# Block one's self-attention: dividing the output of each pair by its softmax denominators instead of dividing the weights

## What was changed

The exponentials go to TensorE undivided. Beside the output, TensorE multiplies the turned exponentials with `mask_pair`, a matrix of zeros and ones that sums, for each output channel, the weights of that channel's head; the sums land in the same PSUM bank, in 112 columns next to the output's. VectorE inverts these 128x112 sums, multiplies the output by them, and then adds the bias. The sum over the keys, the reciprocal of 128x16 and the multiplication of the 128x896 weights, with their buffers `total` and `pr`, are gone. ScalarE waits for the transposes of pair n - 3, instead of the weights of that pair, before it writes `e` again.

```diff
--- before.py
+++ after.py
@@ -427,17 +427,16 @@
         top = sb("top", [128, H])
         shifted = sb("shifted", [128, HQ])
         e = pair("e", [128, HQ])
-        total, inv = sb("total", [128, H]), sb("inv", [128, H])
-        pr = pair("pr", [128, HQ])
+        inv, out = sb("inv", [128, KK]), sb("out", [128, KK])
         pt = pair("pt", [KK, HALF, 128])
         sp_ = ps("sp", [128, 4, BANK])
         tp = ps("tp", [128, 2, BANK])
         vp = ps("vp", [128, BANK])
         op = ps("op", [128, BANK])
         names = ("set_once", "q_copied", "h_doubled", "k_spread", "s_done", "top_ready", "s_shifted", "exped",
-                 "summed", "inverted", "p_ready", "p_turned", "p_copied", "v_done", "v_ready", "o_done", "o_out")
+                 "inverted", "divided", "p_turned", "p_copied", "v_done", "v_ready", "o_done", "o_out")
         (set_once, q_copied, h_doubled, k_spread, s_done, top_ready, s_shifted, exped,
-         summed, inverted, p_ready, p_turned, p_copied, v_done, v_ready, o_done, o_out) = (sem(s) for s in names)
+         inverted, divided, p_turned, p_copied, v_done, v_ready, o_done, o_out) = (sem(s) for s in names)
         beat = sem("beat")
 
         def pair_tokens(n):
@@ -495,12 +494,12 @@
                                              start=True, stop=True)
                         last.then_inc(v_done, 1)
                     if live(1):
-                        pe.wait_ge(p_ready, n)
+                        pe.wait_ge(exped, n)
                         for j in range(HALF):
                             if j % 4 == 0 and live(2):
                                 wait_apart(pe, p_copied, 2 * n - 3 + j // 4, beat)
                             last = pe.transpose(tp[0:KK, j // 4, 128 * (j % 4):128 * (j % 4) + 128],
-                                                pr[1 - p][:, KK * j:KK * j + KK], m.ident[:, :])
+                                                e[1 - p][:, KK * j:KK * j + KK], m.ident[:, :])
                             if j % 4 == 3:
                                 last.then_inc(p_turned, 1)
                     if live(2):
@@ -511,11 +510,18 @@
                         for b in range(2):
                             for a in range(2):
                                 for g in range(4):
-                                    last = pe.matmul(op[32 * g:32 * g + 32, NQ * b:NQ * b + NQ],
-                                                     vs[p][:, b, a, 32 * g:32 * g + 32],
-                                                     pt[p][:, 2 * g + a, 64 * b:64 * b + NQ],
-                                                     start=a == 0, stop=a == 1, tile_position=(0, 32 * g),
-                                                     skip_group_check=True)
+                                    pe.matmul(op[32 * g:32 * g + 32, NQ * b:NQ * b + NQ],
+                                              vs[p][:, b, a, 32 * g:32 * g + 32],
+                                              pt[p][:, 2 * g + a, 64 * b:64 * b + NQ],
+                                              start=a == 0, stop=a == 1, tile_position=(0, 32 * g),
+                                              skip_group_check=True)
+                        for a in range(2):
+                            for g in range(4):
+                                last = pe.matmul(op[32 * g:32 * g + 32, KK:2 * KK].rearrange("p (b q) -> p b q", b=2),
+                                                 m.mask_pair[:, D * a + 32 * g:D * a + 32 * g + 32],
+                                                 pt[p][:, 2 * g + a, :].rearrange("p (b q) -> p b q", b=2)[:, :, 0:NQ],
+                                                 start=a == 0, stop=a == 1, tile_position=(0, 32 * g),
+                                                 skip_group_check=True)
                         last.then_inc(o_done, 1)
                 sweep(pe, step, 2, total=PAIRS)
 
@@ -545,7 +551,7 @@
                     if live(1):
                         act.wait_ge(s_shifted, n)
                         if live(3):
-                            act.wait_ge(p_ready, n - 2)
+                            act.wait_ge(p_turned, 2 * n - 4)
                         act.activation(e[1 - p][:, :], shifted[:, :], ACT.Exp, scale=SCALE).then_inc(exped, 1)
                 sweep(act, step, 2, total=PAIRS)
 
@@ -576,19 +582,6 @@
                                       m.mask_pair[:, :].rearrange("p (o a c) -> p o a c", o=1, a=2)
                                       .to_broadcast([KK, 2, 2, D]), ALU.mult).then_inc(v_ready, 1)
 
-                def weights(n, p, live):
-                    dve.wait_ge(exped, n + 1)
-                    dve.reduce_sum(total[:, :], heads(e[p][:, :]), axis=AX.X).then_inc(summed, 1)
-                    dve.wait_ge(summed, n + 1)
-                    if live(1):
-                        dve.wait_ge(p_ready, n)
-                    dve.reciprocal(inv[:, :], total[:, :]).then_inc(inverted, 1)
-                    dve.wait_ge(inverted, n + 1)
-                    if live(2):
-                        dve.wait_ge(p_turned, 2 * n - 2)
-                    dve.tensor_tensor(heads(pr[p][:, :]), heads(e[p][:, :]), spread(inv), ALU.mult
-                                      ).then_inc(p_ready, 1)
-
                 def step(n, p, live):
                     if live(0):
                         shift(n, p, live)
@@ -596,10 +589,12 @@
                     if live(2):
 
                         dve.wait_ge(o_done, n - 1)
-                        dve.tensor_scalar(m.att[:, pair_tokens(n - 2)], op[:, 0:KK], m.bqkv[:, 2:3], None, ALU.add
+                        dve.reciprocal(inv[:, :], op[:, KK:2 * KK]).then_inc(inverted, 1)
+                        dve.wait_ge(inverted, n - 1)
+                        dve.tensor_tensor(out[:, :], op[:, 0:KK], inv[:, :], ALU.mult).then_inc(divided, 1)
+                        dve.wait_ge(divided, n - 1)
+                        dve.tensor_scalar(m.att[:, pair_tokens(n - 2)], out[:, :], m.bqkv[:, 2:3], None, ALU.add
                                           ).then_inc(o_out, 1)
-                    if live(0):
-                        weights(n, p, live)
                 sweep(dve, step, 2, total=PAIRS)
 
 
```

## The computation

```python
def _sdpa(q, k, v):
    scale = 1.0 / np.sqrt(D)                      # D = 8 in each of 16 heads
    s = jnp.einsum('bqhd,bkhd->bhqk', q, k) * scale
    p = jax.nn.softmax(s, axis=-1)
    return jnp.einsum('bhqk,bkhd->bqhd', p, v)
...
    h = _ln(x)                                    # x: 32 sequences of 56 tokens, 128 channels
    qkv = (h @ Wqkv + bqkv).reshape(Bx, Nx, 3, H, D)
    q, k, v = (qkv[:, :, 0], qkv[:, :, 1], qkv[:, :, 2])
    a = _sdpa(q, k, v).reshape(Bx, Nx, C)
    x = x + (a @ Wos + bos)
```

## The kernel as it stood

| What | Value |
|---|---|
| Median of 3 runs | 2003.58 us (1997.53 to 2010.41) |
| Profiled execution, its own time | 2005.73 us |
| Its span in the profile | 2003.9 us |
| Busy over the span: TensorE, VectorE, ScalarE, GpSimd | 1716.5, 1383.8, 1286.6, 995.7 us |
| Stage of the change: first maximum to last bias add | 160.8 to 269.0 us |
| Granted TensorE clock, 155 to 160 us, 160 to 170, 170 to 180 | 0.72, 0.84, 0.79 |
| Granted TensorE clock, 220 to 260 us | 1.00 |
| VectorE busy in 10 us, from 210 to 220 us and from 230 to 240 us | 9.27, 9.19 us |

### Its profile

One profiled execution on the slowest core, in us unless ns is written; L12 is line 12 of the kernel. 1 busy time (PEld: TensorE's weight loads), 2 busy tenths in 40 slices (PEclk: granted clock), 3 DMA queues, 4 the chain that ended last, 5 costly groups with the idle time before them and its releaser, 6 DMA issues. The chain is left out here.

```text
span 2003.9 us, 58952 instructions
## 1 busy us (share of the span) xinstructions
PE 1716.5 (86%) x21268; PEld 1148.3 (57%) x21268; DVE 1383.8 (69%) x2204; ACT 1286.6 (64%) x2257; POOL 995.7 (50%) x1175
## 2 busy tenths in 40 slices
PE   7986676899999999998788885568999999999988
PEld 7963342656566656665446553335666666666654
DVE  7867966666667666767323337965888888888873
ACT  4533342777777777777433434337999999999963
POOL 5616605454545454544000004516888888888840
PEclk9988986999999999999899996568999999999989
DMA  9600003344444444343218930001111101111000
GB/s 384 219 1 1 0 31 62 83 99 93 100 98 95 98 95 103 90 103 74 105 65 341 358 142 1 0 31 40 40 46 46 46 33 44 46 46 46 31 1 19
DMA packets 48980, 168.00 MB, mean 84 GB/s; under 512 B 14992, under 2 KB 15504, under 8 KB 48912
## 3 DMA queue, kind: packets, MB, share of 16 engines
q1 hardware_dynamic: 48912, 167.09, 27.1%
HBM read 129.25 MB, written 0.92 MB: 65 GB/s over the span
## 5 line engine op out<-in xcount | busy, mean ns | idle before, releaser
L1185 DVE TENSOR_REDUCE c_part<-c_mxp 128x2 f32<-128x1000 f32 x288 | 345.6, 1200 | 143.6 <-PE c_mxp L1061 143.1
L1129 ACT ACTIVATE c_e<-c_stp 125x896 f32<-125x896 f32 x384 | 346.5, 918 | 123.2 <-PE c_stp L1078 117.9
L1832 ACT ACTIVATE c_e<-c_sp,alpha 128x750 f32<-128x750 f32 x448 | 392.8, 895 | 16.9 <-PE c_sp L1777 16.9
L1854 DVE TENSOR_SCALAR c_pt<-c_tp 125x768 bf16<-125x768 f16 x448 | 245.6, 550 | 2.3 <-PE c_tp L1790 0.8
L1790 PE MATMUL c_tp<-ident_h,c_ph 128*128 128x128 f16 x2688 | 224.3, 220 | 19.4 <-DVE c_pt L1854 16.1
L1790 PEld LDWEIGHTS c_tp<-ident_h,c_ph 128*128 128x128 f16 x2688 | 178.0, 98 | 106.4 <-DVE c_pt L1854 60.6
L1868 DVE TENSOR_SCALAR c_ph<-c_e,c_inv 128x1500 f16<-128x1500 f32 x224 | 232.5, 1038 | 0.1
L1777 PE MATMUL c_sp<-c_ki,c_qb 128*128 128x375 bf16 x896 | 218.9, 326 | 10.2 <-ACT c_e L1832 9.7
L985 POOL TENSOR_TENSOR c_qs<-c_topt,pack_ 7x384 f16<-7x384 f16 (+1 forms) x128 | 68.6, 554 | 288.2 <-DVE c_topt L1199 285.7
L1096 PE MATMUL c_pvp<-c_e,c_vx 125*32 125x168 f32 (+1 forms) x6144 | 173.8, 261 | 1.0 <-ACT c_e L1129 1.0
L1843 ACT ACTIVATE c_rounded<-c_pp,round,rdelta 128x500 f32<-128x500 f32 (+1 forms) x192 | 149.4, 778 | 36.1 <-PE c_pp L1766 22.5
(11 more groups left out here) (246 smaller groups left out, 3238.3 us busy)
## 6 DMA issues: line engine op xcount, KB each, us to landing
c_ct<-in_ctx_turned SPq DMA_DIRECT2D x64, 750.0 KB, 4.1
l_cn<-in_ctx_rows SPq DMA_DIRECT2D x32, 774.0 KB, 5.1
f_cn<-in_ctx_rows SPq DMA_DIRECT2D x32, 774.0 KB, 5.5
c_ks<-c_kh SPq DMA_DIRECT2D x512, 46.9 KB, 2.1
f_ct<-in_ctx_turned SPq DMA_DIRECT2D x32, 750.0 KB, 7.0
c_ks<-c_kl SPq DMA_DIRECT2D x256, 46.9 KB, 2.1
pack_<-in_pack SPq DMA_DIRECT2D x4, 946.0 KB, 18.6
x_<-in_x_turned SPq DMA_DIRECT2D x1, 896.0 KB, 7.3
```

The costliest lines, as they stand in the source:

```text
L1129: act.activation(e[:, j % (2 * GROUP), :].rearrange("p (a c) -> p a c", a=2), stp[0:KP, 2 * (j % 2):2 * (j % 2) + 2, 0:448], ACT.Exp, scal ...
L1185: dve.reduce_max(part[:, t:t + 5:4, k:k + 1], mxp[:, 0:2, 0:500], axis=AX.X).then_inc(piece_max, 1)
L1832: act.activation(e[t % E_BUFFERS][:, HALF * h:HALF * h + HALF] .rearrange("p (k c) -> p k c", k=2), sp_[:, 2 * h:2 * h + 2, 0:375], ACT.Ex ...
L1854: dve.tensor_scalar(pt[p][:, 6 * h:6 * h + 6, 128 * t:128 * t + 128], tp[0:KP, h, 0:6 * 128].rearrange("p (j c) -> p j c", j=6), HALF_ROUN ...
```

## Forecast, written ahead of the run

VectorE bounds block one's self-attention, with TensorE nearly the limit afterwards. 15 periods x 1.4 = 21 us, plus about 2 us net from fill less drain, gives 23 us less: 1980.5 us, range 1970 to 1991.

## On the chip

The kernel now needs 1.5% less time.

The kernel after took 1972.91 us (median of 4 runs, 1972.23 to 1980.6) against 2004.53 us for the kernel before (median of 4, 1997.53 to 2010.41): a ratio of 0.9849 with a 95% interval of 0.9829 to 0.9868, or 26 to 34 us less. The profiled execution took 1973.47 us, with a span of 1971.7 us.

The account below looks back on a forecast made before the run.

Parts of the forecast that it names:

- VectorE gains 1.75 us a pair: Block one's self-attention: 2.93 us of VectorE work removed per pair, 1.18 us added, so 6.5 falls to about 4.75 us.
- TensorE becomes nearly the limit: Same stage: TensorE's period of about 6.8 us less its 2.46 us wait leaves 4.4 us, before the new denominator products.
- the estimated 0.4 to 0.6: TensorE's new denominator products: 0.4 to 0.6 us, estimated from the output product's 0.60, partly inside an existing wait.
- The step that missed: Average period in the self-attention stage taken as 5.1 us a pair, with some early pairs at the lower clock.
- the 4.8 to 5.0: Self-attention stage: VectorE and TensorE both come out near 4.8 to 5.0 us a pair.
- the prediction's 1.4 us a pair: Saving per period in the self-attention stage, counted over 15 periods as 21 us.
- The 2 us from a shorter fill less a longer drain: Ends of the self-attention stage's pipeline: about 2 us net saved, beside the 21 us from the periods.
- The strongest way to slower: Clock stays 1.2 GHz through the stage: TensorE up to 9.8 us a pair, 53 us more, 2056 us; slower given 0.04.

## Review

### Why the prediction was right in its mechanism and short by about a quarter in its size

**The main cause.** VectorE set the pace of the stage, and the change takes work off it. The period, which is the mean time from one pair's maximum to the next pair's, fell from 6.50 to 4.68 us, and the stage, from its first maximum to the first instruction of the next stage, from 109.0 to 81.7 us. One run put a sum over the keys (1.07 us) and a reciprocal of 128x16 (0.25 us), like the two that the change removes, back on VectorE as work that nobody waits for. Its period was 6.02 us, its stage 103.0 us, and its total 0.9967 of the kernel before (0.9946 to 0.9988) instead of 0.9849. So 21 of the 27 us of the stage are VectorE's time for those two instructions (the bias add, too, was 0.10 us a pair longer there). The wide multiply that went (1.56 us) and what came in its place (1.53) nearly cancel.

**"VectorE gains 1.75 us a pair" was close, from two errors that offset each other, so that the closeness is in part luck.** The work fell by less: the sum, the reciprocal and the wide multiply took 2.90 us a pair over the whole stage, and 1.53 us came instead: 0.85 for the reciprocal of 128x112, 0.27 for the multiply, and 0.41 because the bias add grew from 0.33 to 0.74 us. That is 1.37 us. The prediction took the bias add as unchanged. It also put VectorE's idle time, which it had seen, at nothing: VectorE had waited about 0.37 us a pair for ScalarE's exponentials before it could sum them, and after the change it never reads them. In the run with the two instructions put back, VectorE had nearly the same work as before (6.14 against 6.08 us a pair) but not that wait, and the stage was 6.0 us shorter than before, 0.38 a pair. The sizes fit; no run took out the wait alone.

**"TensorE becomes nearly the limit" was right.** It is busy 8.91 of 10 us beside VectorE's 9.55, and with GpSimd's spread of the keys left out in 14 of the 16 pairs it was the busier one, 9.47 against 9.02, at 4.37 us a pair. The denominator products took 0.57 to 0.59 us, in the estimated 0.4 to 0.6.

**The step that missed: 5.1 us a pair on average, because early pairs would run at the lower clock.** The granted clock was 1.00 from 170 to 230 us, where it had been 0.79 to 0.92 between 170 and 220 us before. Behind the two short intervals of the fill (2.73 and 4.46 us) and one of 6.00, every interval was 4.35 to 4.91 us; the thirteen behind the fill average 4.85, inside the 4.8 to 5.0 that the prediction had ahead of its allowance for the clock. The rows of before could not settle this. They showed TensorE idle for 2.46 us in a pair, and after the change that gap was gone. Nor was the low clock costing much before: intervals at the full clock, between 219 and 246 us, were 6.79 to 6.93 us, those between 180 and 219 us 6.03 to 6.80, and one ahead of them 7.55. Ahead of the masking of the values, VectorE sat idle for TensorE for only 1.2 us in the whole stage of the kernel before (160 to 270 us: busy us, mean ns, idle before):

```profile
L573 DVE TENSOR_TENSOR s_vs<-s_vp,pack_ 112x512 f32<-112x512 f32 x16 | 10.9, 683 | 1.2 <-PE s_op L514 1.2
```

With most of the spread left out of the kernel before, the intervals from 185.59 us on were 5.92 to 6.00 us at clocks from 0.83 to 1.00. For these thirteen intervals the prediction's 1.4 us a pair should have been 6.58 - 4.85 = 1.73; with the fill the mean is 1.82, and the stage 27 us shorter instead of 23.

**The 2 us from a shorter fill less a longer drain.** The first two intervals are 11.89 - 7.19 = 4.70 us shorter together, 1.2 us more than two later ones; the drain, from the last maximum to the next stage, is 11.5 us before and after. So this term came as about 1.2 us.

**The strongest way to slower, TensorE at 1.2 GHz through the stage, did not come.** The clock was at 2.4 GHz from 170 to 230 us. The denominator products alone, added to the kernel before, left the total at 1.0005 of it (0.9983 to 1.0027).

**What stays open.** The spans differ by 32.2 us, the stage by 27.3 less a start that is 0.6 us later. The rest lies behind the stage, where the code is the same. The time from the next stage's start to the end is 1734.1 us in the profile of the kernel before and 1728.6 in that of the kernel after. With the two VectorE instructions put back it is 1740.3, with the denominator products alone 1742.4, and with most of the spread left out 1734.4 (before) and 1735.1 (after). The 5.5 us are inside that spread of values; whether the change has any part in them was not tested.

### What to carry to other kernels

Where a softmax is bounded by VectorE, dividing the output instead of the weights can pay, but not by the ratio of the sizes, here 128x112 numbers a pair instead of 128x896. The wide multiply that went (1.56 us) was paid back by a reciprocal of 112 columns, a small multiply and a slower bias add (1.53 together). The gain was the sum, made by TensorE in time that it had to spare, the small reciprocal, and a wait. Price the removed waits as well as the removed work: an instruction that reads another engine's late result costs the bounding engine its wait too (here about 0.37 us a pair). And look at where the operands of a moved instruction lie: the same bias add cost 0.33 us from PSUM and 0.74 from SBUF, while GpSimd was busy.

### What the runs showed of the hardware

**A short VectorE instruction held up by GpSimd.** The bias add of 128x112 takes 0.28 us in SBUF when GpSimd is quiet and 0.74 on average over the stage beside GpSimd's spread of the keys. In one pair of the kernel after, GpSimd begins two products of 3.34 / 2 = 1.67 us at 201.67, and the first, taken as half of the two, ends at 203.34. VectorE's add starts at 202.63 and ends at 203.43, 0.09 us after that. It looks blocked until the GpSimd instruction ends, not slowed. The longest add points the same way: it starts at 172.86, GpSimd's two products (3.34 us) at 172.88, and it ends at 174.64, again 0.09 us behind the first; there the two starts are too close to tell which came first.

```profile
172.86 1.78 DVE L596 TENSOR_SCALAR att<-s_out,pack_ 128x112 f32<-128x112 f32 x1
172.88 3.34 POOL L467 TENSOR_TENSOR s_kb<-k_,pack_ 128x896 f32<-128x896 f32 x2 [0.81 <-PE s_sp L484]
```

The multiply ahead of the add, which reads PSUM, took 0.27 us with and without the spread. The kernel before shows both sides of it (timeline, start us and us):

```profile
230.11 4.18 POOL L468 TENSOR_TENSOR s_kb<-k_,pack_ 128x896 f32<-128x896 f32 x2 [2.61 <-PE s_sp L485]
...
230.78 1.96 DVE L589 TENSOR_TENSOR s_pr<-s_e,s_inv 128x896 f32<-128x896 f32 x1
```

VectorE's multiply, 1.09 us when alone, took 1.96, and GpSimd's two products 4.18 instead of 3.34. That fits the first product holding up VectorE, and VectorE holding up the second. The Trainium skill states this in "SBUF — State Buffer", section "Who interferes with whom": VectorE and GpSimd share a pair of ports under an exclusive lock, which VectorE wants for a two-input operation with both inputs in SBUF and for `tensor_scalar` in its two-port mode, and the second to issue blocks until the first has finished. This case's traces agree, with the 0.09 us above and with the 1.09 us of the multiply when the spread was left out; that the add runs in that mode no run here shows. Leaving out the spread in 14 of the 16 pairs shortened the period by 6.50 - 5.91 = 0.59 us before, of which the multiply's own 1.56 - 1.09 = 0.47 is the most, and by 4.68 - 4.37 = 0.31 after, where TensorE became the busier engine.

**A reciprocal is dear by the column.** On VectorE it took 253 ns for 16 columns and 849 for 112: (849 - 253) / 96 = 6.2 ns a column, where the sum of 896 columns took 1.09 us, 1.2 ns a column. Of the change's new work on VectorE (1.53 us a pair) it is more than half.
